# Fewer waits between the last weight loads of an expert layer, and squares of both halves added on VectorE before their column sum

**Profile.** One profiled execution on the slowest core, in us unless ns is written; L12 is line 12 of the kernel. 1 busy time (PEld: TensorE's weight loads), 2 busy tenths in 40 slices (PEclk: granted clock), 3 DMA queues, 4 the chain that ended last, 5 costly groups with the idle time before them and its releaser, 6 DMA issues.

```text
span 2414.3 us, 41765 instructions; the slowest of 8 cores (2396.1 to 2414.3 us)
## 1 busy us (share of the span) xinstructions
PE 2050.6 (85%) x15449; PEld 1457.8 (60%) x15449; DVE 943.1 (39%) x2392; ACT 832.5 (34%) x1107; POOL 243.4 (10%) x300
## 2 busy tenths in 40 slices
PE   5899999999999999998886179878686787877877
PEld 3577777777777777777442057656464555555542
DVE  5454444545454554533454732322031222222216
ACT  5445455555645455566455010000000000000005
POOL 0000000000000000010000012111111111211103
PEclk9999999999999999999997579989898998988988
DMA  9789697979889797889988949999999999999898
GB/s 245 163 114 114 108 122 113 111 109 118 111 114 114 106 122 115 106 148 108 164 219 173 158 97 245 224 243 233 242 233 238 229 228 244 231 235 214 215 271 311
DMA packets 65639, 423.09 MB, mean 175 GB/s; under 512 B 10242, under 2 KB 10788, under 8 KB 37284
## 3 DMA queue, kind: packets, MB, share of 16 engines
q0 software_dynamic: 29952, 242.51, 67.7%
q1 hardware_dynamic: 34128, 177.22, 22.3%
q10 hardware_dynamic: 1364, 0.70, 0.1%
HBM read 593.68 MB, written 158.33 MB: 311 GB/s over the span
## 4 chain that ended last, share of the span: by engine, by line
PE 64%; DMA 16%; DVE 6%; another core or an unknown queue 4%; ACT 3%; issue 3%; DVEq 2%; ACTq 1%; SPq 0%; POOL 0%; POOLq 0%
PE pA L711 20%; PE pS L631 9%; PE pF L665 8%; PE pY L1321 7%; DMA s_w1c<-w 6%; PE pG L1306 5%; PE pV L1306 5%; DMA s_w2c<-sc_w 4%; PE pF L678 4%; DMA s_w2c<-w 2%; DMA s_w1c<-sc_w 2%; DVE s_oh L1246 1%; PE pF L530 1%; PE pH L510 1%
## 5 line engine op out<-in xcount | busy, mean ns | idle before, releaser
L817 ACT ACTIVATE s_et<-pS,s_bias 128x1024 bf16<-128x1024 f32 x512 | 569.8, 1114 | 462.3 <-PE pS L631 458.9
L711 PE MATMUL pA<-s_v,s_et 128*128 128x257 bf16 x4096 | 546.7, 274 | 17.8 <-DVE s_oc L736 7.9
L711 PEld LDWEIGHTS pA<-s_v,s_et 128*128 128x128 bf16 x4096 | 388.9, 98 | 132.4 <-issue 59.8
L1358 ACT ACTIVATE s_gs<-pG 128x512 bf16<-128x512 f32 x128 | 76.4, 597 | 846.7 <-PE pG L1306 846.7
L1306 PE MATMUL pG<-s_xgT,s_w1c 128*128 128x256 bf16 x2048 | 256.4, 288 | 107.1 <-DMA s_w1c<-w 88.6
L631 PE MATMUL pS<-s_qt,s_kt 128*128 128x256 bf16 x2048 | 307.4, 273 | 3.8 <-ACT s_et L817 2.0
L1306 PEld LDWEIGHTS pG<-s_xgT,s_w1c 128*128 128x128 bf16 x2048 | 209.8, 103 | 146.5 <-issue 111.9
L1321 PE MATMUL pY<-s_w3c,s_hb 128*128 128x512 bf16 x1024 | 261.0, 413 | 32.3 <-DMA s_w3c<-w 32.3
L1390 DVE TENSOR_TENSOR s_hb<-pV,s_gs 128x512 bf16<-128x512 f32 x128 | 88.4, 691 | 460.6 <-PE pV L1306 459.7
L1306 PE MATMUL pV<-s_xgT,s_w2c 128*128 128x256 bf16 x2048 | 239.2, 276 | 22.9 <-DMA s_w2c<-w 22.9
L1306 PEld LDWEIGHTS pV<-s_xgT,s_w2c 128*128 128x128 bf16 x2048 | 202.1, 99 | 65.3 <-issue 29.4
(11 more groups left out here) (235 smaller groups left out, 1646.6 us busy)
## 6 DMA issues: line engine op xcount, KB each, us to landing
sc_w<-w POOLq DMA_DIRECT2D x108, 1024.0 KB, 13.3
s_w1c<-sc_w SPq DMA_DIRECT2D x36, 1024.0 KB, 25.5
s_w2c<-sc_w SPq DMA_DIRECT2D x36, 1024.0 KB, 33.7
s_w3c<-sc_w SPq DMA_DIRECT2D x36, 1024.0 KB, 40.6
s_w1c<-w POOLq DMA_DIRECT2D x28, 1024.0 KB, 41.2
s_w2c<-w POOLq DMA_DIRECT2D x28, 1024.0 KB, 57.0
s_w3c<-w POOLq DMA_DIRECT2D x28, 1024.0 KB, 59.6
s_xstage<-x SPq DMA_DIRECT2D x16, 512.0 KB, 8.2
```

The source lines that it names most:

```text
L711: ins = t.matmul(pA[qt][:, 0:257], s_et[q % 4][:, i * 256 + qt * 128: i * 256 + qt * 128 + 128], s_v[h % 2][:, kt * 257:(kt + 1) * 257], s ...
L817: s.activation(s_et[q % 4][:], pS[q % 2][:], AF.Exp, bias=s_bias[:, h % 2:h % 2 + 1], scale=SCALING).then_inc(exp_s, 1)
L1358: s.activation(s_gs[c % 2][:, k * 512:(k + 1) * 512], pG[k][:], AF.Silu).then_inc(silu_s, 1)
```

**Timings so far.**

| | before |
|---|---|
| time, median of 3 runs | 2420.44 us (2419.39 to 2425.7) |
| profiled execution, its own time | 2416.14 us |
| its span on the slowest core | 2414.3 us (cores 2396.1 to 2414.3) |
| PE / PEld / DVE / ACT / POOL busy | 85% / 60% / 39% / 34% / 10% |
| DMA traffic | 423.09 MB, mean 175 GB/s |
| chain that ended last | PE 64%, DMA 16%, DVE 6%, other 14% |

**Computes.**

```python
def attn(X):
    Q, K, V = proj(Wq), proj(Wk), proj(Wv)             # (8 heads, 2048, 256)
    Q1, Q2, K1, K2 = halves of Q and K                 # 128 wide each
    A1 = einsum('bhqd,bhkd->bhqk', Q1, K1) / sqrt(128)
    A2 = einsum('bhqd,bhkd->bhqk', Q2, K2) / sqrt(128)
    O = (softmax(A1) - lam * softmax(A2)) @ V
    O = O / sqrt(mean(O * O) + EPS) * rms_scale * (1 - LAMBDA_INIT)
    return O @ Wo.T

def ffn(h):                                            # 16 experts, capacity 256
    probs = softmax over tokens of silu(h @ router_w1) @ router_w2
    weights, idx = top_k(probs, 256); weights = weights / weights.sum()
    xin = h[idx]
    y = (silu(xin @ w1) * (xin @ w2)) @ w3             # per expert: 1024 -> 2048 -> 1024
    return scatter_add(idx, y * weights)

x = x + layernorm(attn(layernorm(x)))
x = x + layernorm(ffn(layernorm(x)))
```

**Patch.** In `norm_tensor` one matmul takes the column sums of the added squares, where two matmuls accumulated the two halves. `evac_qk` adds the squares of the first half to those of the second on VectorE, behind a drain, after each second half. In the expert stage the rule from chunk 56 on is dropped, on both queues. Only one wait of the kind is left: the copies of chunk 62 start once w2 of chunk 61, the last that is not a cast chunk, has landed. Chunk 62 had this wait before, too; 63 follows 62 on the same queue.

```diff
     def norm_tensor(t, slot):
-        for et in range(2):
-            ins = t.matmul(pF[1][0:1, :], s_oc_b[:], s_sq[:, slot * 1024 + et * 512: slot * 1024 + (et + 1) * 512],
-                           start=(et == 0), stop=(et == 1))
-        ins.then_inc(nm_t, 1)
+        t.matmul(pF[1][0:1, :], s_oc_b[:], s_sq[:, slot * 1024 + 512: slot * 1024 + 1024],
+                 start=True, stop=True).then_inc(nm_t, 1)
...
-        v.tensor_mul(s_sq[:, slot * 1024 + et * 512: slot * 1024 + (et + 1) * 512], dst, dst).then_inc(sq_v, 1)
+        ins = v.tensor_mul(s_sq[:, slot * 1024 + et * 512: slot * 1024 + (et + 1) * 512], dst, dst)
+        if et:
+
+            v.drain()
+            ins = v.tensor_add(s_sq[:, slot * 1024 + 512: slot * 1024 + 1024],
+                               s_sq[:, slot * 1024 + 512: slot * 1024 + 1024], s_sq[:, slot * 1024: slot * 1024 + 512])
+        ins.then_inc(sq_v, 1)
...
     def ffn_sync(y):
         for n, c in enumerate(CAST):
             y.wait_ge(y_t, c - RING + 1)
-            if c >= IN_ORDER and c - 1 not in CAST:
+
+            if c - 1 == LAST_WAY:
                 second_there(y, c - 1)
...
-    IN_ORDER = NCH - 8
+    LAST_WAY = max(c for c in range(NCH) if c not in CAST)
...
             if c not in CAST:
-                if c >= IN_ORDER and c - 1 in CAST:
-                    second_there(g, c - 1)
                 load_chunk(g, c)
```

**Estimate beforehand.** Attention was taken as bound by TensorE, the expert stage by the transfers. Terms: 12 us attention + 1 head stage - 1 added sums + 6 dropped waits = 18 us less, 2402 us, range 2387 to 2417 us.

**Outcome.** Run time stayed within half a per cent, down by 0.3%.

| | before | after |
|---|---|---|
| time, median of 8 runs | 2423.53 us | 2415.01 us |
| ratio, 95% interval | | 0.997 (0.9958 to 0.9982) |
| profiled execution, its own time | 2416.14 us | 2417.31 us |
| its cores, mean of the 8 spans | 2405.1 us | 2400.5 us |

The change is 0.3% faster, some 7 us of the forecast 18; the interval reaches from 4 to 10 us. A single execution does not show the gain on its slowest core: the two profiled ones took 2416.14 us before and 2417.31 us after, while the mean of their eight cores fell by 4.6 us.

What follows compares the result with a forecast made beforehand.

Steps and rivals of the forecast that it cites:

- What a dropped column sum is worth: Attention on TensorE: one of two column sums dropped, 56 matmuls at 0.22 us each, 12 us less.
- The 1 us counted for the head stage: Head stage: 8 column-sum matmuls dropped, counted at 0.22 us each, 1 us less.
- What the added sums cost: VectorE: 64 added sums, some 22 us on an engine busy 487 of 1005 us, counted as 1 us of delay.
- What the dropped waits are worth: Expert stage, 2158 to 2334 us: at the earlier transfers' share some 10 us shorter, counted as 6 us gain.
- The way to a slower end: Last loads: chunk 61 takes some 45 us, holds back last two copies over 20 us; about 2430 us; slower 0.09.
- That the expert stage moves forward with attention: Expert stage behind attention: moves forward as a whole, since its loads start from the attention's end; no separate size.

**Why the prediction was too large.**

The main cause of the measured 0.3%: the column sums that were dropped gave their 12.1 us, and the added sums that replace them took 4.7 us back, because in two steps of every head they stand on VectorE in front of work that TensorE waits for. The dropped waits at the end gave about 1 us at most. Together that is 7.4 us to a little over 8, and some 7 us were measured. The forecast was 18 us less, 2402 us.

- **What a dropped column sum is worth: right.** The forecast counted 0.22 us for each of 56 matmuls in attention, 12 us. Eight steps of each head became 0.216 to 0.217 us shorter, 12.1 us over 7 heads. Its reason, that the first of a pair costs more, holds as well: the one that is left has about 0.3 us of the chain, an estimate from 1.8% of 1005 us and some 58 of them. The 1 us counted for the head stage can't be told from the scatter: the first exponential starts at 97.0 us instead of 98.0, mean of 8 cores, which lie between 95.1 and 101.7 us before.
- **What the added sums cost: the first step that failed.** The forecast put 1 us on them, since VectorE was busy only 487 of 1005 us and the norm is needed steps later. Both are true, and neither is the question. The sum also delays whatever follows it on VectorE, and twice in the 64 steps of a head that is the scaling of O, for which TensorE's transposes wait. Those two steps became 0.333 us longer each, 4.7 us over 7 heads. With the sum put behind the scaling of O and nothing else changed, both went back from 1.881 to 1.549 us and the head from 134.36 to 133.69 us.
- **What the dropped waits are worth: the second step that failed.** The forecast read the transfers' share of 0.94 to 0.96 of the last 176 us, against 1.01 earlier, as some 10 us of idle time and counted 6 us as gain. Hardly anything was won. The loads did go out 19 to 25 us earlier, and on the core that was read (core 7) the share of the first 43 us of that stretch rose from 0.94 to 1.02, but what was moved there only from 226 to 231 GB/s: a share is time in which packets are under way, not bytes, and with more loads at once each took longer, 43.36 us instead of 17.43 for w2 of chunk 61. The first load that waits for the last chunk went out 176.5 instead of 176.9 us behind the start of chunk 51, and the end came 1.1 us earlier, within the scatter of the cores. With the waits dropped and the column sums as before, the ratio was 0.9987 (0.9966 to 1.0008) and the mean of the cores 2416.3 us against 2416.2. The 0.94 was also that core's own: before the change four of the eight cores had 1.01 or 1.02 there, and the mean was 0.99.
- **The way to a slower end: its mechanism came, its price did not.** It was said that chunk 61 would take some 45 us when it shares the transfers, and hold back the last two copies by over 20 us. It took 43.36 us on the core where it had taken 17.43. But it also went out 25 us earlier, so it landed where it had landed, and the copies behind it went out at 150.8 instead of 149.5 us behind the start of chunk 51. With the one wait that was left taken out, too, they went out 22 us earlier, and the end came only 1 us earlier.
- **That the expert stage moves forward with attention: right for the change, but near its limit.** The expert stage began 249 to 251.5 us behind attention's last exponential on all cores of both kernels. It stops being so when attention gets a little faster. The conversions of weights that go on beside attention then fall behind, and the last two run into the first stores of the next stage: with the sum behind the scaling of O, up to six of eight cores began the expert stage 7 to 14 us later relative to attention, and the 4.7 us won in attention did not show in the time (ratio to the kernel before 0.9992, 0.9969 to 1.0015). With the added squares alone two of eight cores were late already, by 8 and 11 us. With those two conversions cut to 8 of 128 rows the stores were on time on all cores and the ratio was 0.9946 (0.9931 to 0.9962). That last run also moves two conversions' bytes less, and its data is partly other data, so it shows the cause and not a finished kernel.

Open: in each profile the seven heads take some 5 to 13 us more than seven undisturbed ones, mean over the cores. It was 4.9 us before and 6.9 with the dropped waits alone, and 7.1 to 12.5 in the six profiles with added squares, 8.9 in that of the changed kernel. So in the two profiles that are compared the heads gained 3.4 us and not 7.4. Whether the added squares bring some of these disturbances with them, or the executions differ by chance, is not shown; what is shown step by step is the 7.4 us of the undisturbed heads.

**What to carry to other kernels.**

An instruction added to an engine that is half idle costs what the next instruction behind it in the queue makes others wait: look not only for who needs its result, but for what stands behind it and who waits for that. A gap in the transfers' share is no gain in hand while the bytes stay the same; count when the last byte lands. And when a compute stage gets shorter, look at what runs beside it at its pace, here the conversions of weights: 12 us less of attention was enough for them to fall behind on most cores.

**What the runs showed of the hardware.**

- Dropping a matmul of 512 columns from a stream at a granted clock of 1.00 freed 0.216 to 0.217 us in every one of eight steps of a head, though the rows of these matmuls show 377 ns; the gain is the pace of the stream, not the length of the row. The Trainium skill ("TensorE: Matmul & The Clock Gate", section "Back-to-back issue gap") gives about 216 ns for an isolated gap at 512 columns and says a stream in a real kernel runs at about 131 ns. The trace agrees with the first figure and not with the second.
- Loads of two queues let go together carried hardly more than loads in turn: 234.1 GB/s instead of 233.5 from 2010 to 2334 us, mean of the eight cores, with the end within about 1 us. The Trainium skill ("DMA: Bandwidth & Descriptors", section "Issuing engines are not separate DMA queues") says that transfers of all issuing engines run on the same 16 DMA engines and interleave; the runs agree: w2 of chunk 61 took 43.36 us among other loads and 17.43 us before.
- Two conversions of 1 MB that went out 7 and 16 us behind attention's end made a store of 512 KB land in 34.53 us on the core where the median of the 16 stores was 12.8 us; with 8 of 128 rows in these two conversions the longest took 16.5 us on the same core.
